# Attention: the causal masks of the transposed scores as an affine select on Pool, the second mask product of the scores half as wide

### Which function is being tuned?

```
q, k, v = split_heads(q), split_heads(k), split_heads(v)
scores = einsum('bhqd,bhkd->bhqk', q, k)
causal = tril(ones((T, T), dtype=bool))
scores = where(causal, scores, -inf) / sqrt(HEAD_SIZE)
attn = softmax(scores, axis=-1)
out = einsum('bhqk,bhkd->bhqd', attn, v)
```

### What does the change do?

The mask product of the transposed scores is gone, with its constant. Instead Pool sets to zero, in place, what lies above the diagonal of the exponentials, after each of the three units: 4 heads x 128 columns, again 4 x 128, and 8 x 128, in float32. The values products wait for Pool's counter instead of ScalarE's. In the scores by query, the second half of the mask's contraction (rows 64 to 127 of a block) covers only columns 64 to 127, the only ones where that half of the mask is not zero.

```diff
@@ attention, Pool
+            zero = pool.to_reg(0.0)
             for s in range(2):
                 ...
                 take_v(s, s)
+
+            def causal(n, f):
+
+                for u in range(UNITS):
+                    pool.wait_ge(exp_done, 6 * n + 2 * u + 5)
+                    pool.sem_inc(seen, 1)
+                    diagonal = prob0[f][:, QH * u:QH * (u + 1), 0:P] if u < 2 else prob1[f][:]
+                    nc.gpsimd.affine_select(diagonal, diagonal, [[0, diagonal.shape[1]], [1, P]], ALU.is_ge, zero,
+                                            base=0, channel_multiplier=-1).then_inc(causal_done, 1)
+
+            causal(0, 0)
+            causal(1, 1)
+            causal(2, 0)
+            causal(3, 1)
             with pool.Fori(0, NB // 2 - 1) as i:
                 for s in range(2):
 
                     pool.wait_ge(pv_done, 4 * i + 2 * (s + 1))
                     take_v(2 * i + 2 + s, s)
+                    for f in range(2):
+                        causal(4 * i + 4 + 2 * s + f, f)
@@ scores (TensorE)
                 for a in range(2):
                     for par in range(2):
                         rows = slice(K * par, K * (par + 1))
-                        last = nc.tensor.matmul(masked[par], k.identd[rows, a, :],
-                                                bc(k.maskqd[rows, a, :].unsqueeze(1), [K, masked[par].shape[1], P]),
+                        above = P // 2 * a
+                        last = nc.tensor.matmul(masked[par][:, :, above:P], k.identd[rows, a, :],
+                                                bc(k.maskqd[rows, a, above:P].unsqueeze(1),
+                                                   [K, masked[par].shape[1], P - above]),
                                                 start=False, stop=(a == 1), skip_group_check=True)
@@ scores_t (TensorE)
-                            nc.tensor.matmul(banks[par][:, i * count:(i + 1) * count], left, right,
-                                             start=(i == 0 and w == 0), stop=False, skip_group_check=True)
-                masked = [b.rearrange("p (i t) -> p i t", t=count)[:, :, 0:P] for b in banks]
-                for a in range(2):
-                    for par in range(2):
-                        rows = slice(K * par, K * (par + 1))
-                        last = nc.tensor.matmul(masked[par], k.identd[rows, a, :],
-                                                bc(k.maskkd[rows, a, :].unsqueeze(1), [K, each, P]),
-                                                start=False, stop=(a == 1), skip_group_check=True)
-                        if a == 1:
-                            last.then_inc(st_ready, 1)
+                            last = nc.tensor.matmul(banks[par][:, i * count:(i + 1) * count], left, right,
+                                                    start=(i == 0 and w == 0), stop=(w == 1), skip_group_check=True)
+                            if i == each - 1 and w == 1:
+                                last.then_inc(st_ready, 1)
@@ values (TensorE)
-                pe.wait_ge(exp_done, 6 * n + 9)
+                pe.wait_ge(causal_done, UNITS * (n + 1))
```

More of the change, by code:

```diff
@@ L120, in setup @@
     k.sin1 = load("sin1", [P, T], d["c_sin1"], when=LATE)
-    halves = {n: load(n, [P, 2, P], None, BF16) for n in ("identd", "maskqd", "maskkd")}
-    k.identd, k.maskqd, k.maskkd = (halves[n] for n in ("identd", "maskqd", "maskkd"))
-    for n, src in (("identd", "c_identb"), ("maskqd", "c_maskq"), ("maskkd", "c_maskk")):
+    halves = {n: load(n, [P, 2, P], None, BF16) for n in ("identd", "maskqd")}
+    k.identd, k.maskqd = halves["identd"], halves["maskqd"]
+    for n, src in (("identd", "c_identb"), ("maskqd", "c_maskq")):
         for r in range(2):
@@ L638, in attention @@
         (s_ready, max_done, st_ready, exp_done, pv_done, mparts_ready, mT_ready, mT_done, v_done, oT_done, o_ready,
-         attn_ready, aT_ready, aT_done, wo_ready, wo_done, zeros, steps) = (sem(n) for n in (
-             "s max st exp pv mparts mT mTdone vdone oTdone o attn aT aTdone wo wodone zeros steps").split())
+         attn_ready, aT_ready, aT_done, wo_ready, wo_done, causal_done, seen, steps) = (sem(n) for n in (
+             "s max st exp pv mparts mT mTdone vdone oTdone o attn aT aTdone wo wodone causal seen steps").split())
         nload = 16 * 2 * (1 + len(TERMS))
```

### What did one profiled run look like?

The page is one execution under the profiler, slowest core; times in us unless marked ns, Lnnn a source line. Parts: engine busy times, 40 slices in busy tenths (PEclk is TensorE's granted clock), DMA queues, the critical chain, the costliest instruction groups (busy, mean ns, idle before and its releaser), DMA issues. The chain is left out here.

```text
span 2339.0 us, 44145 instructions
## 1 busy us (share of the span) xinstructions
PE 1976.2 (84%) x13907; PEld 1370.3 (59%) x13907; DVE 1723.0 (74%) x3616; ACT 1218.8 (52%) x2352; POOL 660.1 (28%) x524
## 2 busy tenths in 40 slices
PE   4775999999959999999999997899989996467665
PEld 2443666666647667766776675666666664344443
DVE  5665888888757666776677674887788876689986
ACT  2443555555555556656665653556556553344442
POOL 0330000000035444544454452212121121244443
PEclk9997999999979999999999998999999998687877
DMA  6664222222100000000000000000000000101110
GB/s 208 171 179 118 79 74 80 73 80 74 44 1 1 1 1 0 0 0 0 0 0 0 0 1 1 1 0 0 0 0 0 0 0 0 36 37 40 40 40 23
DMA packets 113075, 82.00 MB, mean 35 GB/s; under 512 B 14249, under 2 KB 105633, under 8 KB 112385
## 3 DMA queue, kind: packets, MB, share of 16 engines
q1 hardware_dynamic: 109144, 75.09, 10.9%
q10 hardware_dynamic: 3880, 6.28, 0.8%
HBM read 49.83 MB, written 27.30 MB: 33 GB/s over the span
## 5 line engine op out<-in xcount | busy, mean ns | idle before, releaser
L1146 POOL TENSOR_TENSOR b_hidlow<-b_hid,b_hidhigh 128x512 fp32r<-128x512 f32 x272 | 350.4, 1288 | 402.8 <-ACT b_hidhigh L1184 402.8
L1315 DVE TENSOR_TENSOR b_gu<-b_act_g,b_u 128x512 f32<-128x512 f32 x256 | 174.2, 681 | 170.3 <-ACT b_act_g L1204 170.2
L876 ACT ACTIVATE a_prob<-a_t 128x512 f32<-128x512 f32 x384 | 208.4, 595 | 170.2 <-PE a_t L757 170.2
L1204 ACT ACTIVATE b_act_g<-b_g 128x512 f32<-128x512 f32 x272 | 162.7, 598 | 220.3 <-PE b_c L1102 205.0
L915 DVE TENSOR_REDUCE a_negmax<-a_s 128x4 f32<-128x1024 f32 (+1 forms) x192 | 234.4, 1222 | 43.3 <-PE a_s L731 41.1
L1184 ACT CAST b_hidhigh<-b_hid 128x512 fp32r<-128x512 f32 x272 | 167.5, 616 | 52.0 <-DVE b_hid L1324 52.0
L1113 PE MATMUL b_out<-b_hidhigh,b_wdhigh 128*128 128x512 f32 x272 | 155.6, 572 | 30.0 <-DVE xT L1330 28.6
L1324 DVE TENSOR_TENSOR b_hid<-b_gu,b_c 128x512 f32<-128x512 f32 x256 | 174.2, 680 | 4.2
L1673 POOL TENSOR_TENSOR c_adtu<-upto,c_adt 128x512 f32<-128x512 f32 x64 | 64.7, 1041 | 258.3 <-DVE c_adt L1752 258.3
L688 POOL COPY a_vst<-v 128x256 f32 (+1 forms) x32 | 12.8, 400 | 415.3 <-PE a_oT L782 415.3
L1508 PE MATMUL c_p<-wconv,c_hpad 128*128 128x256 f32 x512 | 122.5, 389 | 0.0
(11 more groups left out here) (337 smaller groups left out, 4990.7 us busy)
## 6 DMA issues: line engine op xcount, KB each, us to landing
parts_q<-a_partq SPq DMA_DIRECT2D x128, 128.0 KB, 2.3
a_qst<-parts_q SPq DMA_DIRECT2D x128, 128.0 KB
a_kst<-parts_k SPq DMA_DIRECT2D x256, 48.0 KB
parts_k<-a_partk SPq DMA_DIRECT2D x48, 128.0 KB, 2.4
a_kst<-parts_k SPq DMA_DIRECT2D x128, 32.0 KB
d_xg<-xT SPq DMA_DIRECT2D x16, 256.0 KB, 2.3
d_mod<-modrows SPq DMA_DIRECT2D x16, 256.0 KB, 3.2
out<-xT SPq DMA_DIRECT2D x16, 256.0 KB, 2.0
```

Of the source, the lines that this page charges most:

```text
L876: nc.scalar.activation(out, src, ACT.Exp, scale=float(HD) ** -0.5).then_inc(exp_done, 1)
L1146: nc.gpsimd.tensor_tensor(hidp[1][:, slot, :], hid[:, (p + s) % 2, :], hidp[0][:, slot, :].bitcast(F32), ALU.subtract).then_inc(hlow_done, 1)
L1204: nc.scalar.activation(act_g[:, (p + s) % 2, :], ps_g[(p + s) % 2][:], ACT.Silu).then_inc(silu_done, 1)
L1315: nc.vector.tensor_tensor(gu[:, (p + s) % 2, :], act_g[:, (p + s) % 2, :], ps_u[(p + s) % 2][:], ALU.mult).then_inc(gu_done, 1)
```

### How long did it take before?

| | before |
|---|---|
| median of 3 runs | 2346.21 us |
| profiled execution, its own time | 2341.15 us |
| its span | 2339.0 us |
| PE busy | 1976.2 us (84%) |
| DVE busy | 1723.0 us (74%) |
| ACT busy | 1218.8 us (52%) |
| POOL busy | 660.1 us (28%) |
| Pool's copy of the values, 128x256, mean of one | 400 ns |
| ScalarE's exponential, 128x512, x384 | 208.4 us, mean 595 ns |

### What was predicted before the run?

TensorE was taken to bound the attention, with VectorE next, so of 65 us removed only 0.36 us a turn, 23 us, would come out; less 1 us for Pool and VectorE meeting in SBUF, this gave 2324 us, range 2310 to 2342.

### Did it help?

Change in run time: +0.64%.

The changed kernel takes 2361.01 us, the median of 4 runs (2358.24 to 2364.96), against 2346.24 us (2345.46 to 2347.13) before: 14.8 us slower, a ratio of 1.0064, 95% interval 1.0047 to 1.0082. The profiled execution took 2358.24 us.

What follows compares the result with a forecast made beforehand.

Steps and rivals of the forecast that it cites:

- TensorE limits the turn, and the change takes 1.07 us of it out: Attention turn: TensorE, busy 99.27 us of 100, is the limit; ten fewer 256-column mask steps save about 1.07 us, 65 us in all.
- The 0.107 us of a step of 256 columns: TensorE mask products: four span 0.38 us over 256 columns, 0.59 over 512, so one 256-column step costs about 0.107 us.
- VectorE is next, and leaves 0.36 us a turn, 23 us: Attention turn: VectorE, busy 5.4 us, limits next; only 0.17 + 0.08 + 0.11 = 0.36 us comes out, about 63 turns: 23 us.
- The named waits of VectorE: Over 44 turns: scores 7.5 and 17.0 us, maxima 20.2, projection 3.7; 7.5 and 3.7 go, 17.0 loses 0.107 a turn.
- Pool's work hides, since the values products read it a turn later: Pool's selects in the attention: 5.2 us a turn fits inside 6.3, and the values products read the result a turn later.
- The bound for their duration, 5.2 us a turn: Pool's selects: taken at the two-operand rate of 1288 ns over 512 columns, for 512 + 512 + 1024 columns a turn.
- The slow select, the named way to a slower kernel: Pool at twice 2.5 ns a column needs 10.3 us a turn; values products wait, about 2590 us; chance of slower 0.12.
- 1 us for Pool and VectorE meeting in SBUF: Pool's selects beside VectorE's work in SBUF: an allowance of 1 us off the gain, giving 2324 us.

### Why was the prediction wrong?

The main cause: in nearly every turn of the attention, Pool's third select (8 heads x 128 columns, about 1.1 us) runs just when VectorE splits the maxima into bf16 parts, in four steps over 16 columns, and VectorE's two last steps of the split wait until it ends. They take 586 and 626 ns instead of 175 each, 0.86 us a turn, on the chain that sets the turn. With that one select put later and nothing else changed the kernel took 2306.56 us, and with no select at all 2306.57, against 2361.01: the meeting costs 54 us, and without it the change gives 40. The difference, 14 us, is nearly all of the 14.8 us measured. Over the 64 turns the two steps alone are longer by 52 us. In the profiled execution 3 us of the loss come in two turns that take 8.57 us instead of 7.05, in which the clock granted to TensorE fell to 0.50 (1.2 GHz, the lower of its two levels) after it had waited for the held split. Such waits don't always do it: between 508 and 510 us TensorE was busy for 0.55 us of 2, and the clock stayed at 1.00. What decides it stays open. With the select put later, or no selects, the clock stayed at 1.00 throughout the turns of the steady state.

The prediction was 2324 us, range 2310 to 2342, with 0.82 for faster. Its steps:

- *TensorE limits the turn, and the change takes 1.07 us of it out.* Right. Busy 99.27% of a turn of 6.835 us (the prediction had about 6.65) is 6.79 us; with the select put later it is 93.15% of 6.195 us, 5.77: 1.01 us less. The half-wide mask alone, computed at 13.6 us, gave 13.4, with an interval of 7.5 to 15.7. The 0.107 us of a step of 256 columns is a little more than its two spans give, (0.59 - 0.38) / 2 = 0.105 us.
- *VectorE is next, and leaves 0.36 us a turn, 23 us.* The mechanism was right, the term was too small: without the collision a turn became 0.64 us shorter (6.835 to 6.195), 40 us, and at 2306.6 us the kernel lies below the predicted range. The named waits of VectorE fell by 0.38 us a turn, as the sum had it: with the select put later, the waits before the first scores (over 47 turns), the other scores, the turned maxima and the projection are 13.5, 0.0, 19.6 and 0.8 us. The rest is busy time: 81.20% of 6.835 us is 5.55, and 85.68% of 6.195 us in the same stretch is 5.31. The steps' own durations hardly differ (1222 and 1215 ns for the reductions of four heads), but a step that is ready in time starts before the record of the one in front of it ends, so steps without a wait between them cost less than their durations add up to. Before, the reciprocal starts 0.02 us after the reduction in front of it has ended (456.13 against 456.11 us); with the select put later, it starts 0.09 us ahead of that end (451.62 against 451.71). That reading rests on the timelines and on these shares, and no run was made for it.
- *Pool's work hides, since the values products read it a turn later.* Right for the results: with the select put later TensorE waits some 0.2 us a turn for one, and the time is still that of the kernel without selects. The bound for their duration, 5.2 us a turn, was twice too high: 637 ns for 512 columns and 1105 for 1024 make 2.4 us. The slow select, the named way to a slower kernel, did not happen. (Its price of 3.8 us a turn doesn't come out of its own numbers either: 10.3 less 6.65 is 3.65.)
- *1 us for Pool and VectorE meeting in SBUF.* This is the step that failed. It measured 54 us. The term had no row behind it: the prediction asked whether Pool's work fits into a turn, and not what VectorE does at the moment when the last exponential of a turn ends.

The meeting could be read from the kernel before. In one of its turns the last exponentials end at 453.54 us and the split of the maxima runs from 452.85 to 453.65:

```profile
452.46 1.08 ACT L876 ACTIVATE a_prob<-a_t 128x512 f32<-128x512 f32 x2 [0.44 <-PE a_t L757]
...
452.85 0.17 DVE L920 CAST a_mparts<-a_negmax 128x16 bf16<-128x16 f32 x1
...
453.48 0.17 DVE L923 TENSOR_TENSOR a_mparts<-a_mrest,a_mparts 128x16 bf16<-128x16 f32 x1
```

A select released there would just miss it, and so it does: the selects added to the kernel before, products kept, took 2346.25 us against 2346.56. The change also takes an estimated 0.85 us of products from ahead of those exponentials, and most of what follows in TensorE's order is unchanged, so the exponentials come earlier against the split. In the changed kernel the third select starts at 451.61 us, the held cast at 451.73. Each part of the change alone is harmless or good; together they put the two on the same moment.

GpSimd is Pool. Which steps are held agrees with the Trainium skill, "SBUF — State Buffer", section "Who interferes with whom": it says that a VectorE instruction in a two-port mode, which a cast between SBUF tiles can take, meets GpSimd on a shared port pair, and so does one with two SBUF inputs if the GpSimd instruction reads SBUF; that the one that came first has the pair for its whole instruction, and that other VectorE instructions stay clear. Here the cast (SBUF to SBUF) and the subtractions and additions of two SBUF tiles were held, and the reductions, the copy of the turned maxima, the normalising product and the gating, which read PSUM, kept their times beside a select. The select in four pieces fits the hold for a whole instruction: the two steps then took 243 and 292 ns, and the kernel 2315.72 us.

### What carries over to other kernels?

Before giving Pool work on SBUF, place it in the turn: read in the timeline what releases it and what VectorE does in the microsecond after, and look for casts and copies between SBUF tiles and for steps with two SBUF inputs, however small. A step over 16 columns can wait a whole microsecond. If such a step lies on the chain, release Pool by a later event of VectorE, or cut its instruction: here one added wait was worth 54 us, and four pieces 45. And take the meeting at the times after the change, not before it: an engine relieved of work moves everything behind it.

### What did the runs show of the hardware?

- Held work goes both ways. With the selects on the kernel before, VectorE's addition of two SBUF tiles took 747 ns instead of 415 behind a select, and Pool's copy took 584 ns instead of 400 behind that addition.
- The select of float32 in place took 409 ns for 256 columns, 637 for 512 and about 1100 for 1024: some 0.9 ns a column over 0.17 us. Pool's operation on two tensors took 1288 ns for 512 columns, twice that.
- A turn with TensorE busy for 93% instead of 99% kept a granted clock of 1.00 in the steady state. With 83% (the changed kernel) it stayed at 1.00 from 250 to 525 us, and fell to 0.50 for some 3 us near 541 and again near 599 us.
